# Preparing the image chunks of a depthwise convolution: one transpose and a DRAM round trip in place of four weighed copies and four transposes

## The chip, the cores and the metric

The kernel runs on all 8 cores of one Trainium2 chip. Each core works on two of the sixteen images, and no core talks to another. The time is device microseconds of the slowest core. TensorE is the matrix engine, VectorE, ScalarE and GpSimd compute element by element, SyncE (SP in the profile) issues most DMAs.

## What is computed

Two residual layers on x of shape (16, 384, 32, 32), in f32. Both begin with a group norm over 32 groups of 12 channels.

```python
# layer 0: attention, 12 heads of 32, over the 1024 pixels of an image
x = x + attention(group_norm(x), qkv_w, proj_w, proj_b)
# layer 1: depthwise 11x11 convolution
d = relu(1 - |weight_coord - grid|.sum(axes) / radius)   # (4 points, 11, 11): four "tents"
kernels = weights @ d                                     # (384, 11, 11): per channel a mix of 4 tents
x = x + depthwise_conv(group_norm(x), kernels, pad=5)
```

The convolution kernels of all 384 channels are mixes of the same four tents. So the kernel weighs the normalised image of a channel with that channel's four weights, and then a matmul sums over (point, pixel) against a table of the shifted tents.

## The kernel before

**Tiling.** Channels are on the 128 partitions, in CT = 3 tiles. An image has 32 x 32 = 1024 pixels. Attention runs over 6 passes (two images, three groups of four heads) of 16 steps each, 96 steps in all (`LAST`); a step has four score matmuls of 512 columns on TensorE (L1043), four exponentials on ScalarE (L1283), the products with the values (`acc_o`, L1058) and, at times, the denominator sums (`acc_d`, L1070). The row maxima of a later pass are taken by further matmuls (L1022) that VectorE reduces (L1539). GpSimd adds up the probabilities (L807) until step 84, VectorE after that.

**The convolution.** An image is cut into 24 chunks, (b, c): four rows of one channel tile. For each chunk four stages follow each other.

- `weigh` (ScalarE L1230, GpSimd L1371): normalise the 128 pixels and scale them with the channel's weight for each of the four points, two points on each of the two engines, into `zw`, a ring of four slots. GpSimd runs a tiny operation (`pool_carrier`, L1368) ahead of its two.
- `turn` (L1098): four 128 x 128 transposes on TensorE, one for each block of eight pixel columns (`ACROSS` = 4), into one PSUM bank. Afterwards (point, pixel) is on the partitions.
- `turn_out` (VectorE L1594, ScalarE L1315): one copy of 512 columns from PSUM into `z`, a ring of three slots that lies in `stage`.
- `conv` (L1118): four f32 matmuls against `tent`, each 117 to 252 columns wide (each is two records in the trace). One or two chunks add up in a "window" of a PSUM bank, which VectorE then adds to the image (`outputs`, L1605), and SyncE stores a channel tile when it is done (L963, L970).

**Order.** `schedule()` writes one list, `ORDER`, and every engine runs its own share of it in that order. Side work is placed at steps (`place`, `spread`), and `woven()` merges it with the scores by a cost table. In the first image 20 chunks (`CONV_BESIDE`) are placed beside attention from step 82.5 (`CONV_FROM`). Then follow chunk 20, the second image's six projection tiles (L1153, nine matmuls each), chunk 21, the second image's group norm for layer 1, chunks 22 and 23, and the second image's 24 chunks. The norm is a chain: statistics on VectorE, group mean by matmul (L1081), deviation on ScalarE, variance by matmul (L1086, L1088), power on GpSimd, shift on ScalarE (L1212), then the weights times scale and shift (L1223, L1224), for which the first `weigh` waits.

**A round trip that is there already.** For each attention half the softmax denominators are written to DRAM (L957, 8 KB) and read back, each of the four heads' rows repeated over 32 partitions (L959, 256 KB), into `rden`, which GpSimd's divide (L1385) reads:

```python
sp.dma_start(rden[:], den_rows.unsqueeze(1).to_broadcast([HG, D, QN])).then_inc(den_back, 16)
```

## Time and profile before

| | |
|---|---|
| Median of 3 runs | 533.51 us (533.18 to 534.43) |
| Profiled execution | 533.33 us |
| Its span on the slowest core (core 3) | 531.5 us (8 cores: 528.3 to 531.5) |
| TensorE busy | 513.4 us, 97% |
| VectorE, ScalarE, GpSimd busy | 374.4, 310.4, 395.1 us |
| DMA | 35.08 MB, 24.4% of 16 engines on SyncE's queue |

The span is the time from the first to the last instruction on a core. The chain of waits is followed back from the last instruction: at each step to what released it. PE is TensorE, PEld its weight loads, DVE VectorE, ACT ScalarE, POOL GpSimd, SP SyncE, and SPq a DMA issued by SyncE. The DMA share is the mean busy share of the core's 16 DMA engines.

### The profile page before, as it was taken

How to read it: one execution, taken by the hardware profiler on the slowest of the kernel's cores; microseconds unless marked ns; L12 is line 12 of the kernel's file. 1: busy time of each engine (PE TensorE's matmuls, PEld its weight loads, DVE VectorE, ACT ScalarE, POOL GpSimd, SP SyncE). 2: the span in 40 equal slices, each digit the busy share in tenths (PEclk: the TensorE clock that was granted, in tenths of full speed). 3: DMA queues.
4: the chain of work that ended last, by engine and by line, in shares of the span. 5: the costliest groups of instructions: out<-in, count | busy, mean ns of one | idle time of the engine just before them, and what ended most of it. 6: DMA issues, size and time to landing. Idle time of an engine off the chain costs nothing.

```text
span 531.5 us, 8478 instructions; the slowest of 8 cores (528.3 to 531.5 us)
## 1 busy us (share of the span) xinstructions
PE 513.4 (97%) x2878; PEld 345.9 (65%) x2878; DVE 374.4 (70%) x631; ACT 310.4 (58%) x603; POOL 395.1 (74%) x310
## 2 busy tenths in 40 slices
PE   5979999999999999999999999999999999998997
PEld 5868655644565456677665666544467776787997
DVE  3689996676766777656587668777765678674654
ACT  2811665678665665667656645566877687406450
POOL 5510499989999789999997996799997454317560
PEclk9999999999999999999999999999999999998999
DMA  7381381015500253006070005410000101301111
GB/s 221 89 196 41 121 193 46 2 60 123 135 6 9 74 120 81 1 2 190 23 167 22 1 22 120 108 35 1 22 3 21 41 2 60 120 0 41 41 41 40
DMA packets 21027, 35.08 MB, mean 66 GB/s; under 512 B 7224, under 2 KB 9720, under 8 KB 20984
## 3 DMA queue, kind: packets, MB, share of 16 engines
q1 hardware_dynamic: 20840, 34.15, 24.4%
q10 hardware_dynamic: 144, 0.39, 0.4%
q8 instruction: 23, 0.38, 0.3%
q14 instruction: 20, 0.16, 0.1%
HBM read 12.23 MB, written 3.24 MB: 29 GB/s over the span
## 4 chain that ended last, share of the span: by engine, by line
PE 76%; DVE 9%; DMA 6%; SPq 4%; ACT 2%; issue 2%; POOL 1%; ACTq 0%; DVEq 0%; POOLq 0%
PE acc_o L1058 14%; PE side L1118 9%; PE side L1043 8%; PE side L1022 8%; DVE halfmax L1539 7%; PE side L1010 6%; PE score_t L1043 5%; PE score_t L1022 4%; PE acc_d L1070 4%; SPq L940 3%; PE side L1153 3%; PE score_t L1098 2%; DMA qp<-maxrow 2%; PE score_t L1153 2%; PE side L1098 2%
## 5 line engine op out<-in xcount | busy, mean ns | idle before, releaser
L1539 DVE TENSOR_REDUCE halfmax<-side 128x1 f32<-128x512 f32 x236 | 155.5, 682 | 57.7 <-PE side L1022 57.0
L807 POOL TENSOR_TENSOR probsum<-probsum,probs 128x1024 f32<-128x1024 f32 x72 | 170.4, 2433 | 0.0
L1283 ACT ACTIVATE probs<-side 128x512 f32<-128x512 f32 x232 | 132.0, 601 | 56.4 <-PE side L1043 54.5
L807 POOL TENSOR_TENSOR probsum<-probs 128x1024 f32<-128x1024 f32 x48 | 114.0, 2406 | 51.5 <-ACT probs L1283 51.5
L1022 PE MATMUL side<-kp,qp 96*128 96x512 f32 x236 | 96.1, 418 | 2.5 <-DMA qp<-stage 1.9
L1043 PE MATMUL side<-qp,kp 97*128 97x512 f32 x232 | 93.4, 410 | 0.8 <-DMA qp<-maxrow 0.4
L1539 DVE TENSOR_REDUCE halfmax<-score_t 128x1 f32<-128x512 f32 x121 | 80.8, 681 | 17.2 <-PE score_t L1022 17.1
L1058 PE MATMUL acc_o<-probs,v 128*32 128x512 f32 x768 | 92.3, 598 | 0.0
L1283 ACT ACTIVATE probs<-score_t 128x512 f32<-128x512 f32 x121 | 72.2, 601 | 33.4 <-PE score_t L1043 32.0
L1022 PEld LDWEIGHTS side<-kp,qp 96*128 96x128 f32 x236 | 44.4, 189 | 36.6 <-issue 19.6
L1118 PE MATMUL side<-tent,stage 128*128 128x182 f32 (+5 forms) x288 | 55.5, 337 | 0.0
L1043 PEld LDWEIGHTS side<-qp,kp 97*128 97x128 f32 x232 | 43.8, 189 | 14.2 <-DVE halfmax L1539 2.5
L1043 PE MATMUL score_t<-qp,kp 97*128 97x512 f32 x121 | 50.7, 419 | 1.5 <-DMA qp<-maxrow 0.9
L1118 PEld LDWEIGHTS side<-tent,stage 128*128 128x128 f32 x288 | 49.6, 195 | 3.6 <-issue 0.8
L1022 PE MATMUL score_t<-kp,qp 96*128 96x512 f32 x121 | 49.2, 415 | 1.0 <-DMA kp<-zw 0.8
L1058 PEld LDWEIGHTS acc_o<-probs,v 128*32 128x32 f32 x768 | 19.9, 109 | 44.4 <-issue 31.5
L1368 POOL TENSOR_TENSOR pool_carrier<-halfpow 128x1 f32<-128x1 f32 x48 | 12.5, 260 | 33.5 <-PE side L1098 17.2
L1022 PEld LDWEIGHTS score_t<-kp,qp 96*128 96x128 f32 x121 | 22.7, 189 | 15.6 <-issue 6.3
L1230 ACT ACTIVATE zw<-v,wshift,wscale 128x128 f32<-128x128 f32 x48 | 20.4, 484 | 16.0 <-PE score_t L1098 11.3
L1043 PEld LDWEIGHTS score_t<-qp,kp 97*128 97x128 f32 x121 | 22.9, 189 | 9.1 <-issue 2.1
L1070 PE MATMUL acc_d<-probsum,ones_s 128*32 128x512 f32 x208 | 27.1, 593 | 0.3 <-DVE probsum L807 0.3
L1539 DVE TENSOR_REDUCE halfmax<-acc_d 128x1 f32<-128x512 f32 x27 | 18.5, 685 | 8.7 <-PE acc_d L1022 8.7
(187 smaller groups left out, 784.0 us busy)
## 6 DMA issues: line engine op xcount, KB each, us to landing
qp<-stage SPq DMA_DIRECT2D x72, 128.0 KB, 2.4
kp<-zw SPq DMA_DIRECT2D x69, 128.0 KB, 2.4
rden<-den_rows SPq DMA_DIRECT2D x11, 256.0 KB
attn<-in_x SPq DMA_DIRECT2D x4, 512.0 KB, 4.5
y_first<-in_x SPq DMA_DIRECT2D x6, 256.0 KB, 5.9
y_first<-in_x SPq DMA_DIRECT2D x3, 512.0 KB, 6.8
out_y<-y_first SPq DMA_DIRECT2D x3, 512.0 KB, 2.7
v<-in_x SPq DMA_DIRECT2D x3, 512.0 KB, 5.6
```

The lines of the kernel that those rows point to most:

```text
L807: e.tensor_tensor(total, before, probs[:, u % PROB_RING, heads, :], ALU.add).then_inc(done, 1)
L1010: mm = pe.matmul(ps[:], w[:, ct, col:col + P], xn[:, ct, q:q + QN], start=(ct == 0 and part == 0), stop=(ct == CT - 1 and part == 2))
L1022: pe.matmul(ps[:], qp[0:3 * D, s, t // MT, j, t % MT * P:(t % MT + 1) * P], kp[0:3 * D, s, j, keys * QN:(keys + 1) * QN], start=True, stop ...
L1043: pe.matmul(ps[:], kp[0:3 * D + 1, s, j, t * P:(t + 1) * P], qp[0:3 * D + 1, s, qc, j, :], start=True, stop=True).then_inc(st_full, 1)
L1058: mm = pe.matmul(acc_o[D * j:D * j + D, :], v[:, t, h * D:(h + 1) * D], probs[:, u % PROB_RING, j, :], start=(t == 0), stop=(t == KT - 1), ...
L1070: mm = pe.matmul(acc_d[D * j:D * j + D, :], ones_s[:], sums[SUM_HOMES[w]][:, j, :], start=(DEN_FIRST[w] % KT == 0), stop=(last % KT == KT ...
L1098: mm = pe.transpose(ps[:, at * P:(at + 1) * P], blocks[:, at], ident_s[:])
L1118: mm = pe.matmul(part, z[:, slot, h, :], tent[:, ys_in, xs_in], start=(first and h == 0), stop=(last and h == ACROSS - 1), skip_group_chec ...
L1153: mm = pe.matmul(ps[:], w[:, g, cols], at, start=(g == 0 and part == 0), stop=(g == GROUPS - 1 and part == 2))
L1230: act.activation(zw_p, rows, ACT.Identity, bias=shift_p, scale=scale).then_inc(act_weighed, 1)
L1283: act.activation(probs[:, u % PROB_RING, j, :], side[BANK["scores", u, j]][:], ACT.Exp, scale=SCALE).then_inc(exp_done, 1)
L1539: dve.tensor_reduce(halfmax[:, half, col, keys:keys + 1], side[BANK["smax", a, k]][:], AX.X, ALU.max).then_inc(smax_read, 1)
```

## The change

41 of the 48 chunks take a new way. ScalarE normalises the chunk once, 128 columns (`scale`). TensorE makes one transpose of it. VectorE or, for every third chunk, ScalarE copies the 128 x 128 result to `turned_z` (`turn_out`). SyncE writes it to DRAM, 64 KB (`z_out`), and reads it back once for each of the four points, 256 KB with the points as the outermost dimension (`z_in`), into a ring of six slots. GpSimd multiplies the 512 columns by the weights (`weigh`), into `z`, now a ring of four slots. The convolution matmuls are as before; the table of tents and the weights are laid out for the new order of the partitions (point, row, column).

Seven chunks of the second image (`DIRECT`) stay off the round trip: ScalarE scales them and repeats the result four times by a 512-column copy (`repeat`), TensorE makes four transposes, and VectorE multiplies by the weights out of PSUM (`weigh_out`).

The norm loses its last link, the scaled weights. The chunks start at step 85.5, 15 of them are placed beside attention, chunks 15 and 16 come before the projections, chunks 17 to 19 stand between the projections, the parts of the norm and what follows. The transposes of a chunk are placed seven chunks ahead of its convolution (three for a direct one), its read five ahead. `xn_hi` and `xn_lo` share their room with the new ring. A few constants of the cost table and of other placements differ too (`MAX_RATE` 4.12 to 4.1, `READ_LAG` 0.18 to 0.22, `PACK_EARLY` 1.4 to 1.9, and others of that size). The weights are loaded later.

```diff
-Z_RING = 3
-Z_ON_ACT = ((0, 0, 1), (0, 0, 0))
+Z_RING = 4
+SPREAD_RING = 6
 ZW_RING = 4
-POOL_POINTS = 2
+DIRECT = (0, 5, 8, 13, 16, 19, 21)
+DIRECT_AHEAD = 3
+COPIES = 3
+TURN_AHEAD = 7
+IN_AHEAD = 5
+WEIGH_AHEAD = 1
+SCALED_RING = 4
+TURNED_RING = 6
+Z_ON_ACT = ((0, 0, 1), (0, 0, 1))
...
+def direct(b, c):
+
+    return b == BATCHES - 1 and c in DIRECT
+
+
+def turn_place(b, c):
+
+    order = sorted(range(CHUNKS), key=lambda n: (n - (DIRECT_AHEAD if direct(b, n) else TURN_AHEAD), n))
+    return CHUNKS * b + order.index(c)
+
+
+def moved_count(b, c):
+
+    return sum(not direct(n // CHUNKS, n % CHUNKS) for n in range(CHUNKS * b + c))
...
+    def turns_until(n, images):
+
+        keys = [m - (DIRECT_AHEAD if direct(*divmod(m, CHUNKS)) else TURN_AHEAD) for m in range(CHUNKS * images)]
+        return sum(key <= n for key in keys) - 1
...
     def turned(b, c):
-        return [("turn", b, c), ("turn_out", b, c)]
+        if direct(b, c):
+            return [("repeat", b, c), ("turn", b, c), ("weigh_out", b, c)]
+        return [("turn", b, c), ("turn_out", b, c), ("z_out", b, c)]
...
+    def conv(b, c, images):
+
+        n = CHUNKS * b + c
+        jobs = ended(b, c - 1)
+        last = turns_until(n, images)
+        for at in upto("turn", last, images):
+            jobs += [("scale",) + to for to in upto("scale", turn_place(*at) + 1, images)]
+            jobs += turned(*at)
+        jobs += [("z_in",) + at for at in upto("z_in", n + IN_AHEAD, images) if not direct(*at)]
+        jobs += [("weigh",) + at for at in upto("weigh", n + WEIGH_AHEAD, images) if not direct(*at)]
         jobs += [("conv", b, c)]
...
     start = CONV_FROM
-    spread(start - 5, start, weigh_first(0))
-    spread(start, LAST, [job for c in range(CONV_BESIDE) for job in conv(0, c)])
+    place(start - 10, ("load_w",))
+    each = (LAST - start) / CONV_BESIDE
+    for n in range(CHUNKS):
+        at = start + min(n, CONV_BESIDE) * each + max(n - CONV_BESIDE, 0) * LATE_EACH
+        for name, lead in zip(("scale", "turn", "z_in", "weigh"), LEADS):
+            if at - lead < LAST + (TURN_LATE if name != "weigh" else 0):
+                for to in upto(name, n, 1):
+                    place(at - lead, *(turned(*to) if name == "turn" else [(name,) + to]))
+        if n < CONV_BESIDE:
+            place(at, *ended(0, n - 1), ("conv", 0, n))
...
-    for c in range(CONV_BESIDE, CONV_LAST):
-        order += conv(0, c)
-    for i in range(CT * QC):
+    order += conv_to(CONV_FIRST, 1)
+    for i in range(CT):
         order += project(1, i)
-    for c in range(CONV_LAST, CONV_NORM):
-        order += conv(0, c)
-    order += norm_y(1) + weigh_first(1)
-    for c in range(CONV_NORM, CHUNKS):
-        order += conv(0, c)
-    for c in range(CHUNKS):
-        order += conv(1, c)
+    order += conv_to(CONV_LAST, 1)
+    for i in range(CT, CT * QC):
+        order += project(1, i)
+    order += conv_to(CONV_NORM, 1)
+    first, rest = norm_y(1)[:2], norm_y(1)[2:]
+    order += first + conv_to(CONV_NORM + 1, 1) + rest + conv_to(CONV_NORM + 2, 1) + conv_to(CHUNKS * BATCHES, 2)
     return order, placed
...
-CONV_FROM = 82.5
-CONV_BESIDE = 20
-CONV_LAST = 21
-CONV_NORM = 22
+CONV_FROM = 85.5
+CONV_BESIDE = 15
+LEADS = (4.7, 3.7, 2.2, 1.7)
+CONV_LAST = 16
+CONV_FIRST = 17
+TURN_LATE = 0
+LATE_EACH = 0.55
+CONV_NORM = 18
...
+        scaled = [later[:, P * n:P * n + P] for n in range(SCALED_RING)]
+        turned_z = [later[:, P * n:P * n + P] for n in range(SCALED_RING, SCALED_RING + TURNED_RING)]
+        copies = [spread_home[:, C + QN * n:C + QN * n + QN] for n in range(SPREAD_RING, SPREAD_RING + COPIES)]
+        spread_z = [spread_home[:, QN * n:QN * n + QN] for n in range(SPREAD_RING)]
+        convw_s = spread_home[:, QN * SPREAD_RING:QN * SPREAD_RING + C].rearrange("q (t c) -> q t c", t=CT)
+        z_rows = nc.dram_tensor("z_rows", (BATCHES * CHUNKS, P // POINTS, QN), F32, kind="Internal").ap()
...
+            def z_out(b, c):
+
+                sp.wait_ge(turned_ready[z_on_act(b, c)], z_count(b, c))
+                n = moved_count(b, c) % TURNED_RING
+                sp.dma_start(z_rows[CHUNKS * b + c].rearrange("q (h c) -> (q h) c", c=P), turned_z[n]).then_inc(z_written[n], 16)
+
+            def z_in(b, c):
+
+                n = moved_count(b, c)
+                sp.wait_ge(z_written[n % TURNED_RING], 16 * (n // TURNED_RING + 1))
+                if n >= SPREAD_RING:
+                    sp.wait_ge(z_weighed, n - SPREAD_RING + 1)
+                sp.dma_start(spread_z[n % SPREAD_RING],
+                             z_rows[CHUNKS * b + c].unsqueeze(0).to_broadcast([POINTS, P // POINTS, QN])).then_inc(z_landed[n % SPREAD_RING], 16)
...
             def turn_chunk(b, c):
 
                 ps = bank_of(pe, ("turn", b, c))
-                pe.wait_ge(pool_weighed, (b * CHUNKS + c + 1) * POOL_POINTS)
-                pe.wait_ge(act_weighed, (b * CHUNKS + c + 1) * (POINTS - POOL_POINTS))
-                blocks = zw[:, c % ZW_RING].rearrange("c h y p x -> c h (y p x)")
-                for at in range(ACROSS):
-                    mm = pe.transpose(ps[:, at * P:(at + 1) * P], blocks[:, at], ident_s[:])
+                n = turn_place(b, c)
+                rows = scaled[n % SCALED_RING]
+                if direct(b, c):
+                    pe.wait_ge(copies_ready, direct_count(b, c) + 1)
+                    for h in range(ACROSS):
+                        mm = pe.transpose(ps[:, h * P:(h + 1) * P], copies[direct_count(b, c) % COPIES][:, h * P:(h + 1) * P], ident_s[:])
+                else:
+                    pe.wait_ge(scaled_ready, n + 1)
+                    mm = pe.transpose(ps[:, 0:P], rows, ident_s[:])
                 mm.then_inc(turned, 1)
...
+            def scale_chunk(b, c):
+
+                n = turn_place(b, c)
+                if n % CHUNKS == 0:
+                    act.wait_ge(gn_step[1], GN_LINKS[1] * (b + 1))
+                if n == 0:
+
+                    for j in range(HG):
+                        act.wait_ge(packed[j], PACKED * ALL)
+                if n >= SCALED_RING:
+                    act.wait_ge(turned, n - SCALED_RING + 1)
+                form = "c (h y x) -> c h y x" if direct(b, c) else "c (y x h) -> c h y x"
+                act.activation(scaled[n % SCALED_RING].rearrange(form, h=ACROSS, x=BLOCK_X), chunk_rows(b, c), ACT.Identity,
+                               bias=shift[1][:, 0:1], scale=rstd[1][:, 0:1]).then_inc(scaled_ready, 1)
+
+            def repeat_chunk(b, c):
+
+                n = direct_count(b, c)
+                act.wait_ge(scaled_ready, turn_place(b, c) + 1)
+                if n == 0:
+                    act.wait_ge(convw_loaded, 16)
+                if n >= COPIES:
+                    act.wait_ge(turned, turn_place(BATCHES - 1, DIRECT[n - COPIES]) + 1)
+                rows = scaled[turn_place(b, c) % SCALED_RING].rearrange("c (h q) -> c h q", h=ACROSS)
+                act.copy(copies[n % COPIES].rearrange("c (h p q) -> c h p q", h=ACROSS, p=POINTS),
+                         rows.unsqueeze(2).to_broadcast([P, ACROSS, POINTS, P // ACROSS])).then_inc(copies_ready, 1)
...
-                wait_weigh(pool, b, c)
-                pool.tensor_tensor(pool_carrier[:, c:c + 1], halfpow[:], halfpow[:], ALU.add)
-                for p in range(POOL_POINTS):
-                    rows, zw_p, scale, shift_p = weighed(b, c, p)
-                    pool.tensor_scalar(zw_p, rows, scale, shift_p, ALU.mult, ALU.add).then_inc(pool_weighed, 1)
+                n = moved_count(b, c)
+                if n == 0:
+                    pool.wait_ge(convw_loaded, 16)
+                pool.wait_ge(z_landed[n % SPREAD_RING], 16 * (n // SPREAD_RING + 1))
+                if CHUNKS * b + c >= Z_RING:
+                    pool.wait_ge(conv_full, CHUNKS * b + c - Z_RING + 1)
+                part = spread_z[n % SPREAD_RING].rearrange("q (h c) -> q h c", c=P)
+                pool.tensor_tensor(z[(CHUNKS * b + c) % Z_RING], part, convw_s[:, c // CHUNKS_CT].unsqueeze(1).to_broadcast([P, ACROSS, P]),
+                                   ALU.mult).then_inc(z_weighed, 1)
...
-                dve.tensor_copy(z[:, c % Z_RING], side[BANK["turn", b, c]][:].rearrange("q (h c) -> q h c", c=P)).then_inc(z_ready[0], 1)
+                dve.wait_ge(turned, turn_place(b, c) + 1)
+                if n >= TURNED_RING:
+                    dve.wait_ge(z_written[n % TURNED_RING], 16 * (n // TURNED_RING))
+                dve.tensor_copy(turned_z[n % TURNED_RING], side[BANK["turn", b, c]][:, 0:P]).then_inc(turned_ready[0], 1)
+
+            def weigh_out(b, c):
+
+                n = CHUNKS * b + c
+                dve.wait_ge(turned, turn_place(b, c) + 1)
+                dve.wait_ge(conv_full, n - Z_RING + 1)
+                dve.wait_ge(convw_loaded, 16)
+                part = side[BANK["turn", b, c]][:].rearrange("q (h c) -> q h c", c=P)
+                dve.tensor_tensor(z[n % Z_RING], part, convw_s[:, c // CHUNKS_CT].unsqueeze(1).to_broadcast([P, ACROSS, P]),
+                                  ALU.mult).then_inc(z_direct, 1)
...
-    points = np.arange(P) // BLOCK_X % POINTS
+    points = np.arange(P) // (P // POINTS)
```

## Rows read from the trace of the kernel before

**Rows 1.** The page of the slowest core: its span, and part 1.
```profile
span 531.5 us, 8478 instructions; the slowest of 8 cores (528.3 to 531.5 us)
...
PE 513.4 (97%) x2878; PEld 345.9 (65%) x2878; DVE 374.4 (70%) x631; ACT 310.4 (58%) x603; POOL 395.1 (74%) x310
```

**Rows 2.** Busy time by stretch (columns in the first line), beside attention and in the last stage.
```profile
core 3: us, PE busy (x) PEld busy (x) DVE busy (x) ACT busy (x) POOL busy (x), PEclk, DMA share, GB/s
400.00:452.00 52.00, 52.00 (x350) 36.79 (x348) 36.84 (x43) 38.20 (x81) 28.32 (x58) 1.00 0.09 32
...
490.00:528.60 38.60, 38.49 (x255) 36.74 (x253) 22.71 (x38) 14.05 (x32) 16.75 (x48) 1.00 0.09 37
```

**Rows 3.** The chain that ended last, in order of time: start us, us, what.
```profile
383.45 1.85 PE acc_o L1058 x16
...
390.89 1.85 PE acc_o L1058 x16
...
411.27 1.85 PE acc_o L1058 x16
413.13 0.86 PE acc_d L1070 x8
...
414.42 0.44 PE score_t L1098 x4
...
415.09 1.50 PE side L1118 x8
...
421.26 1.85 PE acc_o L1058 x16
...
424.21 0.99 PE side L1118 x8
...
426.12 1.40 PE side L1118 x8
```

**Rows 4.** Instructions that touch `zw`: ns min/median/max, first and last start, forms.
```profile
L1098 PE MATMUL side<-ident_s,zw x84: 270/272/421, 390.0 to 524.3; 128*128 128x128 f32 x84
...
L1230 ACT ACTIVATE zw<-y_first,wshift,wscale x48: 481/496/537, 374.2 to 459.1; 128x128 f32<-128x128 f32 x48
L1371 POOL TENSOR_SCALAR zw<-y_first,wscale,wshift x48: 442/448/1425, 377.8 to 453.9; 128x128 f32<-128x128 f32 x48
```

**Rows 5.** Groups by form (busy us, mean ns), and GpSimd's divide (ns min/median/max).
```profile
L1594 DVE COPY stage<-score_t 128x512 f32<-128x512 f32 x23 | 15.7, 684 | 8.6 <-PE score_t L1098 8.6
L1315 ACT COPY stage<-side 128x512 f32<-128x512 f32 x4 | 2.4, 594 | 0.0
...
L1385 POOL TENSOR_TENSOR attn<-attn,rden x12: 1272/1302/1954, 117.6 to 464.6; 128x512 f32<-128x512 f32 x12
```

**Rows 6.** DMA issues by line: count, KB each, median us to landing.
```profile
kp<-zw SPq DMA_DIRECT2D x69, 128.0 KB, 2.4
rden<-den_rows SPq DMA_DIRECT2D x11, 256.0 KB
...
den_rows<-den_flat SPq DMA_DIRECT2D x11, 8.0 KB, 1.4
```

**Rows 7.** Instructions in order of time: issue of one such read, and its reader.
```profile
406.60 0.54 SPq L959 DMA_DIRECT2D rden<-den_rows  x1
...
411.43 1.28 POOL L1385 TENSOR_TENSOR attn<-attn,rden 128x512 f32<-128x512 f32 x1 [0.76 <-DMA rden<-den_rows]
```

**Rows 8.** Busy time by stretch: this read, a load (458.8 to 463.8), a store.
```profile
407.80:410.80 3.00, 3.00 (x20) 2.71 (x18) 2.23 (x3) 3.00 (x8) 2.87 (x6) 1.00 0.24 87
461.80:462.80 1.00, 1.00 (x9) 0.98 (x7) 1.00 (x4) 0.00 (x0) 0.00 (x0) 1.00 1.00 410
483.80:484.40 0.60, 0.53 (x4) 0.29 (x4) 0.28 (x2) 0.60 (x3) 0.60 (x2) 1.00 0.94 389
```

**Rows 9.** Instructions in order of time: from the last projection through the norm.
```profile
475.62 0.39 PE L1153 MATMUL side<-w_lo,wproj_hi 128*128 128x512 f32 x1
...
478.06 0.35 PE L1081 MATMUL score_t<-mv,gavg_s 128*128 128x3 f32 x2
...
479.06 0.38 PE L1088 MATMUL side<-dev,gavg_s 128*128 128x3 f32 x2 [0.42 <-ACT dev L1205]
...
480.65 0.29 ACT L1212 ACTIVATE shift<-gmean,rstd 128x1 f32<-128x1 f32 x1 [1.64 <-POOL rstd L1362]
```

**Rows 10.** Busy time by stretch, after the norm; PEclk is the granted clock.
```profile
482.00:484.00 2.00, 0.92 (x7) 0.74 (x8) 1.20 (x2) 2.00 (x6) 2.00 (x7) 1.00 0.30 123
484.00:486.00 2.00, 1.61 (x11) 1.41 (x9) 1.19 (x3) 2.00 (x6) 2.00 (x7) 0.76 0.37 147
486.00:488.00 2.00, 2.00 (x10) 2.00 (x10) 0.24 (x1) 1.00 (x3) 2.00 (x7) 0.50 0.00 0
488.00:490.00 2.00, 2.00 (x14) 1.96 (x13) 0.83 (x2) 0.88 (x2) 1.68 (x5) 0.88 0.00 0
```

**Rows 11.** Instructions in order of time: VectorE's last operation.
```profile
528.53 0.59 DVE L1605 TENSOR_TENSOR v<-acc_d,v 128x416 f32<-128x416 f32 x1 [1.76 <-PE acc_d L1118]
```

163 lines of the change are left out of this document (74 added, 89 removed).

## The prediction

> **What bounds the kernel now.** I read the page first: one span of 531.5 us, TensorE busy 97% of it [rows 1]. An average over stages says little, so the next view is busy time by stage. From 400 to 452 us, where convolution chunks run beside the last attention steps, TensorE is busy 52.00 of 52 us, VectorE 36.8, ScalarE 38.2 and GpSimd 28.3; from 490 to 528.6 us, where only convolution is left, TensorE has 38.49 of 38.6 [rows 2]. "Busy" can hide latency, so I checked it against the chain of waits in order of time. Two attention steps with three chunks run from 411.27 to 421.26, 9.99 us. Their pieces are four transposes at 0.44 per chunk, a convolution at 0.99, 1.40 or 1.50, sixteen product matmuls 1.85, the denominator 0.86, and eight score matmuls at 0.23 to 0.24 [rows 3]. They add up to 1.85 + 0.86 + 1.87 + 3 x (0.44 + 1.35 to 1.50), about 10 us: nothing but TensorE. So both stages are bound by the sum of TensorE's work, and a transpose taken away there is worth its slot. The exception is the second norm. After the last projection matmul (slot at 475.62, next instruction due 475.85) come the statistics, the group mean at 478.06, the shift at 480.65 [rows 9], and a stretch in which TensorE is busy 0.92 and 1.61 of 2 us and then runs at 0.50 of its clock, 1.2 GHz, before it returns to 2.4 GHz [rows 10].
>
> **What the change takes away.** *Transposes.* 41 of 48 chunks have one transpose in place of four. Four take 0.44, so one is 0.11, and 41 x 0.33 = 13.5 us leaves TensorE. A single transpose may show more of its length than its share of four; one lasts 0.27 [rows 4], so the bound on the other side is 41 x 0.16 = 6.6 us back. I take 0.11, as the groups of four stand between convolutions without a gap [rows 3]. *Weighing on two engines.* 96 activations of 0.48 to 0.50 and 96 GpSimd operations of 0.45 go [rows 4], with 48 carriers, in return for 48 scale activations of the same size (0.49), seven 512-wide copies on ScalarE (0.59) and 41 GpSimd multiplies of 512 columns. Nearest row for the multiply: 1.30 us, at worst 1.95 [rows 5]. GpSimd then needs 1.3 us per moved chunk where TensorE needs 1.35 + 0.11, so it stays behind; even at 1.95 us, 17 of them in the second image are 33 us under some 50 us of TensorE. VectorE's copy shrinks from 512 columns (0.68) [rows 5] to 128, bounded by 0.2 and 0.68. All these lie beside TensorE, whose cover is large [rows 2]; without that cover the seven copies would cost 4 us.
>
> **What it moves.** Chunks start at step 85.5 in place of 82.5, and 15 of them are placed beside attention in place of 20. A pair of steps without chunks took 7.44 us (383.45 to 390.89) where its TensorE pieces are 1.85 + 0.86 + 16 x 0.235 = 6.5 [rows 3]. So the 1.75 pairs that lose their filler cost 1.75 x 1.0 = 1.7 us of idle TensorE; bounds 0 and 3. Before the last projection ends there are now 24 single transposes (2.6 us) for 23 groups of four (10.1), and 17 convolutions for 21 (four fewer: one of 1.40, three of 1.50, 5.9 us). The last projection then ends at 475.85 - 7.5 - 5.9 + 1.7 = 464.2, if only TensorE decides. Seven convolutions of the first image are kept for the norm. One stands between the two group-mean matmuls, which delays the second by about 1 us, and shift to first scaled chunk is as long as before: from the end of the last projection 2.2 to the mean, 1.8 for the convolution and the matmul, 1.9 to the shift [rows 9], 0.49 for the scale: 6.4 us, in which TensorE does three convolutions. Idle time there is about 2 us, for 2.4 us and 1.7 us of slow clock before: about 2 us gained.
>
> SyncE gets 83 new DMAs, and waits for a copy or a landed DMA ahead of each. Behind them in its queue stand the last row-maximum DMA, the denominator's round trip and the stores. Of these only the round trip has a reader soon, and its divide has some 10 us before the projections need it. Cost nothing; 3 us if that cover is gone. The small retunings of placements and rates I set at nothing, with 1 us either way.
>
> **What it adds: the round trip.** A moved chunk is written to DRAM (64 KB) and read back four-fold (256 KB), with the four points as the outermost dimension of the source. The kernel before has one transfer of this very form: the denominators, 256 KB, four rows repeated, on the same queue [rows 6]. It is issued at 406.60 and its reader starts at 411.43 [rows 7]. In between, in 407.8 to 410.8, the DMA share is 0.24 and the rate 87 GB/s, while full-width loads show share 1.00 and 410 GB/s, and a store 389 GB/s [rows 8]. So such a read keeps a quarter of the engines full, and not all of them a quarter full: 87 GB/s on 0.24 is 362 GB/s on 1.00, about the rate of a full engine. Its length is 262 KB at a quarter of 410 GB/s = 2.56 us at least, and 3.0 us by its own rate. With the start and the end hidden behind a neighbour I take 2.7; bounds 2.56 and 3.1. The write is spread wide: 64 KB at 410 = 0.16 us of every engine, landing between 1.4 and 2.4 us after issue [rows 6].
>
> No row shows two such reads in flight, so whether the next one takes the same quarter or another is the open term. I take the same: same shape, same queue, and nothing in the program names another. Then each moved chunk costs that quarter 2.7 + 0.16 = 2.86 us, twice what TensorE needs for it. The Trainium skill, "DMA: Bandwidth & Descriptors", section "Why a DMA increments its semaphore by 16 and not by 1", says that a DMA is split over the largest number of engines up to 16 that divides both sides' slowest dimension, and on this path always the lowest-numbered ones; by that rule a leading broadcast of four stays on four engines, the same for every chunk. The trace agrees with the four (share 0.24); no run here shows which four.
>
> *Beside attention* the chunks are 0.7 step apart. A pair of steps with them is 1.85 + 1.87 + 2.86 x 1.46, about 7.9 us without and 8.8 with a denominator, so 2.8 to 3.1 us per chunk: the quarter is just full. The denominators' read (2.7) and a store (512 KB, 1.35) come on top, the lead of 2.2 steps (8.8 us) leaves 3 us after start 1.2, read 2.7, landing 0.6 and multiply 1.3. I take 2 us late; bounds 0 and 8 (at 3.1 us each). *In the second image* the first read can be issued 6.4 + 0.9 (transpose and copy) + 2.0 (write) = 9.3 us after the last projection. It starts 1.2 later [rows 7, 8], then come 17 reads and writes and three stores: 17 x 2.86 + 3 x 1.35 = 52.7 us. TensorE's own work there is 24 x 1.35 + 17 x 0.11 + 7 x 0.44 = 37 us and hides in it. After the last read: landing 0.6, multiply 1.3, last convolution 0.99, and from its end to the span's end 3.0 (528.53 to 531.5) [rows 11].
>
> **Sum (forecast).** 464.2 + 2 + 9.3 + 1.2 + 52.7 + 0.6 + 1.3 + 1.0 + 3.0 = 535.3 us of span. The profiled run took 533.33 us for its span of 531.5, 1.8 more, and the median of the runs is 533.51, the same within 0.2. So 537.1 us. Own range: with 2.56 us per read, no delay beside attention and nothing else late, 464.2 + 10.5 + 17 x 2.72 + 4.0 + 5.9 + 1.8 = 532.6; with 3.1 us and 8 us late, 550.
>
> **Rival A, faster: successive reads take different engines.** Then the quarter is no queue, and TensorE's sum decides: 464.2, convolutions 17 to 23 (9.8), the second image 37.3, norm matmuls 0.5, 2 us idle, 3.0 at the end: 516.8, with 1.8 it is 518.6 us. For it: TensorE bounds everything today [rows 2, 3], and three quarters of the DMA engines are idle in such a read [rows 8]. Against it: it needs something that moves a transfer of equal shape to other engines, of which no row shows a trace. It decides as soon as a chunk's read and write cost under 1.9 us of their queue: (49.6 of TensorE after the last projection - 10.5 - 4.0 - 2.9) / 17. With single transposes at their full 0.27 it gives 523.
>
> **Rival B, much slower: the waits also lower the clock.** In the forecast's tail TensorE works 37 of 53 us, with a pause ahead of most moved chunks. The clock fell to 0.50 after a stretch in which TensorE was busy 0.92 and 1.61 of 2 us [rows 10]. Should it stay at 1.2 GHz for much of the tail, a moved chunk costs 2 x 1.46 = 2.9 us, as long as its read, and each of the seven direct ones 3.6 us on top of that: up to 25 us more, half of it hidden. Together with reads at 3.0 us that gives 548 to 560 us, taken as 552. Against it: 70% busy is more than the 0.92 of 2 us, and pauses would be 1 to 1.5 us each.
>
> **How the numbers follow.** Forecast 0.60, rival A 0.28, rival B 0.12. The predicted time is the forecast's, 537. The range must reach into both rivals: 517 to 551. It is wide as it holds both signs; the forecast's own range is 532.6 to 550. The measurement tells about 0.2% (1.07 us) from no change: faster holds rival A and a sliver of the forecast's lower end, 0.31; within 0.2% another part of that end, 0.09; slower the rest, 0.60.
>
> **What the profile after would show.** Right: transposes 41 x 0.11 where 41 x 0.44 stood; DMA share near a quarter, not above, without a break through the second image, reads landing 2.7 to 3 us apart; GpSimd's multiply waiting for DMA and TensorE's convolution waiting for GpSimd, in total some 15 to 20 us; last projection ending near 466. Rival A: DMA share above 0.4 in the tail, convolutions without waits. Rival B: granted clock near 0.8 from 480 us on. Wrong altogether would be a multiply over 2.5 us, or waits of TensorE for ScalarE's scale at every chunk.

## The result, and the profile after

| | before | after |
|---|---|---|
| Median (runs) | 533.97 us (533.18 to 535.68, 4) | 563.29 us (562.67 to 563.85, 4) |
| Ratio to before, 95% interval | | 1.0544 (1.0514 to 1.0575) |
| Profiled execution, its span | 533.33, 531.5 us | 562.82, 561.0 us (core 4; cores 555.3 to 561.0) |
| Start of the last projection matmul | 475.62 | 487.31 |
| From there to the span's end | 55.9 | 73.7 |

The changed kernel is 29.3 us slower. Executions that are over 1.5% longer than the fastest of their kernel, or in which half of the cores run at a lower clock, are left out of all medians and ranges. The forecast was 537.1 us, and the range ended at 551. The tail behind the last projection was forecast at 69.1 us and took 73.7. The last projection was forecast at 466.2 and came at 487.31. So 21 us of the miss lie before the second image's norm, in the part for which the forecast had two microseconds, and 4.6 behind it. (The forecast's 466.2 is the end of that matmul's slot, 0.2 us after its start.) Over the eight cores the last projection starts between 482.8 and 487.6 us, median 485.9, where it was 474.1 to 477.2 before, median 475.1.

The page, against [rows 1]:

```profile
span 561.0 us, 8278 instructions; the slowest of 8 cores (555.3 to 561.0 us)
PE 513.3 (92%) x2755; PEld 337.4 (60%) x2755; DVE 364.1 (65%) x625; ACT 295.7 (53%) x564; POOL 395.2 (70%) x207
PE   5989999999999999999999999999879885987676
PEclk9989999999999999999999999999979897999999
L1466 POOL TENSOR_TENSOR stage<-spread_home 128x512 f32<-128x512 f32 x41 | 55.6, 1358 | 82.8 <-DMA spread_home<-z_rows 74.9
z_rows<-zw SPq DMA_DIRECT2D x41, 64.0 KB, 6.0
```

TensorE is busy as long as before (513.3 us against 513.4), although it issues 123 fewer matmuls. That is a trap of this row: a matmul at half the clock counts as busy for twice the time. The 82.8 us for which GpSimd stood idle before its 41 multiplies, 74.9 of them for the reads, point to the place. The write of 64 KB takes 6.0 us to land in the median, where the forecast had 1.4 to 2.4.

Busy time by stretch of core 4, columns as in [rows 2]; the first row has its counterpart there, the second reaches from step 80 to the last projection, the last two are in the second image's chunks:

```profile
400.00:452.00 52.00, 44.71 (x250) 29.88 (x250) 32.39 (x36) 28.73 (x58) 22.97 (x16) 0.90 0.29 93
383.00:487.31 104.31, 87.45 (x458) 57.67 (x457) 61.12 (x85) 48.62 (x99) 48.10 (x31) 0.90 0.33 104
500.00:520.00 20.00, 14.18 (x82) 12.12 (x80) 5.96 (x13) 5.89 (x13) 6.99 (x6) 1.00 0.35 127
528.00:530.00 2.00, 1.28 (x8) 0.92 (x7) 0.82 (x2) 0.84 (x2) 1.26 (x1) 1.00 0.24 84
```

Beside attention TensorE is busy 44.71 of 52 us, at a granted clock of 0.90, where it was 52.00 of 52 at 1.00 [rows 2]. Up to the last projection it stands idle 16.9 us of 104.3. No engine is near full in any of these stretches. The last row is the plainest sight of the limit: GpSimd has waited for a read and TensorE is busy 1.28 of 2 us, while the DMA share is 0.24 and the rate 84 GB/s, about that of a single such read in [rows 8].

The tail as GpSimd sees it (start us, us, instruction, in brackets the idle time before it and its releaser):

```profile
505.46 1.27 POOL L1466 TENSOR_TENSOR stage<-spread_home 128x512 f32<-128x512 f32 x1 [1.55 <-DMA spread_home<-z_rows]
508.06 1.26 POOL L1466 TENSOR_TENSOR stage<-spread_home 128x512 f32<-128x512 f32 x1 [1.33 <-DMA spread_home<-z_rows]
510.82 1.27 POOL L1466 TENSOR_TENSOR stage<-spread_home 128x512 f32<-128x512 f32 x1 [1.49 <-DMA spread_home<-z_rows]
514.82 1.27 POOL L1466 TENSOR_TENSOR stage<-spread_home 128x512 f32<-128x512 f32 x1 [2.73 <-DMA spread_home<-z_rows]
519.35 1.27 POOL L1466 TENSOR_TENSOR stage<-spread_home 128x512 f32<-128x512 f32 x1 [3.27 <-DMA spread_home<-z_rows]
```

Undisturbed, the reads land 2.60 and 2.76 us apart, the forecast's 2.7. Twice the distance is 4.0 and 4.5 instead.

Beside attention the same view of SyncE's queue shows what the forecast had set at nothing:

```profile
396.04 0.43 SPq L1015 DMA_DIRECT2D den_rows<-den_flat  x1
401.95 0.52 SPq L1017 DMA_DIRECT2D rden<-den_rows  x1
402.52 0.51 SPq L1037 DMA_DIRECT2D spread_home<-z_rows  x1
...
443.86 0.48 SPq L1015 DMA_DIRECT2D den_rows<-den_flat  x1
450.90 0.52 SPq L1017 DMA_DIRECT2D rden<-den_rows  x1
452.04 0.52 SPq L1037 DMA_DIRECT2D spread_home<-z_rows  x1
```

The denominators' write of 8 KB is issued at 396.04. SyncE can issue the read back (L1017) only when it has landed, and does so at 401.95, 5.9 us later; the second time it is 7.0 us, where 1.4 us was the median before [rows 6]. All that time nothing else leaves SyncE's queue, the next chunk's read among it. Over the eight cores the two waits are between 5.3 and 7.7 us, and from 401 to 403 us the DMA share of core 4 is 0.06: the quarter runs dry. The chain of waits of core 4 (start us, us, what) goes straight through it:

```profile
395.67 0.33 SPq L1029
...
396.04 5.90 DMA den_rows<-den_flat
...
401.95 0.52 SPq L1017
...
402.52 7.25 DMA spread_home<-z_rows
...
409.83 1.94 POOL stage L1466
```

The chunk's read is issued at 402.52, right behind the denominators' read in the same quarter, and lands 7.25 us later. TensorE, without a chunk to convolve, falls idle and then to the lower of its two clocks (columns as above):

```profile
408.00:412.00 4.00, 1.02 (x5) 0.57 (x5) 1.99 (x3) 2.08 (x4) 1.93 (x1) 0.81 0.30 102
412.00:416.00 4.00, 4.00 (x12) 3.37 (x13) 0.00 (x0) 0.45 (x1) 1.27 (x1) 0.50 0.26 97
```

Busy 1.02 of 4 us, and then 4.00 of 4 at 0.50, that is 1.2 GHz.

The denominators' write is not the only one that SyncE stands for. Ahead of a chunk's read it waits for that chunk's own write (L1037, for `z_rows`): 43.3 us in 19 waits on core 4, of which 10.6 us lie before the last projection.

### The profile page after: what moved, and what is told of

The parts are those of the page before. It is cut to its first block, busy times and chain, and to the rows that moved or that the text cites. A ratio compares the mean times of both kernels' runs of the same rounds, so it can differ in the third digit from the quotient of the medians.

```text
span 561.0 us, 8278 instructions; the slowest of 8 cores (555.3 to 561.0 us)
## 1 busy us (share of the span) xinstructions
PE 513.3 (92%) x2755; PEld 337.4 (60%) x2755; DVE 364.1 (65%) x625; ACT 295.7 (53%) x564; POOL 395.2 (70%) x207
## 4 chain that ended last, share of the span: by engine, by line
PE 66%; issue 15%; POOL 9%; DMA 4%; DVE 3%; ACT 2%; SPq 1%; POOLq 0%; ACTq 0%; DVEq 0%
PE acc_o L1137 13%; PE side L1101 10%; PE side L1122 8%; POOL stage L1466 7%; PE side L1089 6%; PE score_t L1101 5%; PE score_t L1122 4%; PE side L1204 4%; PE acc_d L1149 3%; PE side L1238 2%; PE side L1072 2%; PE score_t L1238 2%; DVE halfmax L1635 2%; PE score_t L1089 2%; DMA spread_home<-z_rows 1%
## 5 line engine op out<-in xcount | busy, mean ns | idle before, releaser
L1377 ACT ACTIVATE probs<-side 128x512 f32<-128x512 f32 x224 | 128.6, 601 | 53.5 <-PE side L1122 51.6
L1466 POOL TENSOR_TENSOR stage<-spread_home 128x512 f32<-128x512 f32 x41 | 55.6, 1358 | 82.8 <-DMA spread_home<-z_rows 74.9
L1635 DVE TENSOR_REDUCE halfmax<-score_t 128x1 f32<-128x512 f32 x127 | 85.2, 681 | 28.7 <-PE score_t L1101 28.6
L1122 PE MATMUL side<-qp,kp 97*128 97x512 f32 x224 | 90.7, 413 | 0.0
L1204 PE MATMUL side<-tent,stage 128*128 128x182 f32 (+5 forms) x288 | 60.5, 358 | 17.0 <-POOL stage L1466 15.3
L1204 PEld LDWEIGHTS side<-tent,stage 128*128 128x128 f32 x288 | 51.5, 205 | 25.3 <-POOL stage L1466 20.5
L1101 PE MATMUL score_t<-kp,qp 96*128 96x512 f32 x127 | 52.9, 422 | 0.4 <-ACT probs L1377 0.3
L1101 PEld LDWEIGHTS score_t<-kp,qp 96*128 96x128 f32 x127 | 24.1, 191 | 19.6 <-issue 9.7
L879 DVE TENSOR_TENSOR probsum<-probsum,probs 128x1024 f32<-128x1024 f32 x16 | 23.9, 1511 | 10.8 <-ACT probs L1377 10.8
L1377 ACT ACTIVATE probs<-acc_d 128x512 f32<-128x512 f32 x38 | 22.8, 600 | 14.9 <-PE acc_d L1122 12.2
```

Source lines behind the costliest of these rows:

```text
L879: e.tensor_tensor(total, before, probs[:, u % PROB_RING, heads, :], ALU.add).then_inc(done, 1)
L1101: pe.matmul(ps[:], qp[0:3 * D, s, t // MT, j, t % MT * P:(t % MT + 1) * P], kp[0:3 * D, s, j, keys * QN:(keys + 1) * QN], start=True, stop ...
L1122: pe.matmul(ps[:], kp[0:3 * D + 1, s, j, t * P:(t + 1) * P], qp[0:3 * D + 1, s, qc, j, :], start=True, stop=True).then_inc(st_full, 1)
L1204: mm = pe.matmul(part, z[slot][:, h], tent[:, ys_in, xs_in], start=(first and h == 0), stop=(last and h == ACROSS - 1), skip_group_check=True)
L1377: act.activation(probs[:, u % PROB_RING, j, :], side[BANK["scores", u, j]][:], ACT.Exp, scale=SCALE).then_inc(exp_done, 1)
L1466: pool.tensor_tensor(z[(CHUNKS * b + c) % Z_RING], part, convw_s[:, c // CHUNKS_CT].unsqueeze(1).to_broadcast([P, ACROSS, P]), ALU.mult).t ...
```

## The experiments

**The theory.** Every read of 256 KB with the points outermost falls on the same quarter of the DMA engines. In the second image this sets the time directly, about 2.75 us for each read. Beside attention it acts by two further ways. Small writes, which the theory takes to be spread over all engines, wait behind reads in the quarter. And SyncE, which stands for them in order, holds back the next read, so that the quarter runs dry after it was crowded. **The rivals:** that the round trip itself is too long or GpSimd's multiply too slow; that the number of DMAs on SyncE's queue is the cost; that the order of GpSimd's queue or the direct chunks are.

### The same read spread over all engines

```diff
-                             z_rows[CHUNKS * b + c].unsqueeze(0).to_broadcast([POINTS, P // POINTS, QN])).then_inc(z_landed[n % SPREAD_RING], 16)
+                             z_rows[CHUNKS * b + c].unsqueeze(1).to_broadcast([P // POINTS, POINTS, QN])).then_inc(z_landed[n % SPREAD_RING], 16)
...
-    points = np.arange(P) // (P // POINTS)
+    points = np.arange(P) % POINTS
```

The partition is now pixel x 4 + point; the tables, the weights and the direct chunks' copies follow. Sizes, counts and order of all work are those of the changed kernel.

> The changed kernel with one thing altered: the read back of a moved chunk has the 32 pixels as its outermost dimension and the four points inside (partition = pixel x 4 + point; tables, weights and the direct chunks' copies follow). Same bytes, same 2 KB pieces, same number of transfers. Theory Q (a read with four outermost stays on one quarter of the DMA engines, the same each time, and that queue sets the end): the read spreads over all engines, about 0.7 us each, the DMA share in a read is near 1, TensorE is bound by its own work again: 516 to 523 us. Rival W (the cost is the round trip's latency, SyncE's waits and GpSimd's waits, whatever the spread): within 2% of the changed kernel, 552 to 566 us.

Measured: 525.81 us (522.82 to 528.48), ratio to before 0.9846 (0.9789 to 0.9903). This is 37.5 us less than the changed kernel, from the order of two dimensions. It is 2.8 us above the expected range. The times of this kernel lie apart, two near 523 and two above 528, and in the trace its slowest core starts the last projection at 472.81, where the median of the eight is 464.9. Page, issues to landing, and the same stretch of the last stage:

```profile
span 526.4 us, 8278 instructions; the slowest of 8 cores (517.1 to 526.4 us)
PE 504.9 (96%) x2755; PEld 337.0 (64%) x2755; DVE 362.5 (69%) x625; ACT 295.4 (56%) x564; POOL 395.6 (75%) x207
...
spread_home<-z_rows SPq DMA_DIRECT2D x41, 256.0 KB, 3.6
z_rows<-zw SPq DMA_DIRECT2D x41, 64.0 KB, 2.3
```

```profile
500.00:520.00 20.00, 20.00 (x126) 19.16 (x125) 9.13 (x18) 5.46 (x14) 12.65 (x10) 1.00 0.58 187
```

TensorE is busy 20.00 of 20 us where it was 14.18, the DMA share goes up to 0.58, and the tail is 53.6 us. SyncE's waits for the chunks' writes shrink from 43.3 us to 8.1 (over the eight cores from 39.6 to 43.3 down to 8.1 to 13.3). With as many instructions on every engine, this leaves the spread of the read as the cause. GpSimd's multiply is about as long (1.40 us in the mean against 1.36), and the round trip has as many steps.

### Four reads of 64 KB

```diff
-                sp.dma_start(spread_z[n % SPREAD_RING],
-                             z_rows[CHUNKS * b + c].unsqueeze(0).to_broadcast([POINTS, P // POINTS, QN])).then_inc(z_landed[n % SPREAD_RING], 16)
+                for p in range(POINTS):
+                    sp.dma_start(spread_z[n % SPREAD_RING][p * (P // POINTS):(p + 1) * (P // POINTS)],
+                                 z_rows[CHUNKS * b + c]).then_inc(z_landed[n % SPREAD_RING], 16)
...
-                pool.wait_ge(z_landed[n % SPREAD_RING], 16 * (n // SPREAD_RING + 1))
+                pool.wait_ge(z_landed[n % SPREAD_RING], 16 * POINTS * (n // SPREAD_RING + 1))
```

> The changed kernel with the 256 KB read issued as four reads of 64 KB, one for each point, 32 rows each, layout as in the changed kernel. Theory Q: each spreads over all engines, so the quarter is no longer a queue; SyncE pays four issues of about 0.5 us per chunk, 2.1 us, under 2.75: 520 to 535 us. Rival W: the same waits and more issues, 563 us or more.

Measured: 533.85 us (531.63 to 538.91, 9 runs), ratio 1.0004 (0.9973 to 1.0035); tail 59 us. The layout and all else stay those of the changed kernel, and 29 us go. Four times as many DMAs on SyncE's queue (164 in place of 41) are cheaper than one on a quarter of the engines, so the mere number of DMAs wasn't the cost. It ends 8.0 us behind the kernel above. A likely reason, not tested by itself, is SyncE's own time: it takes 1.76 to 2.25 us to issue four, with 0.42 us for the write beside them, which is longer than the 1.46 us that TensorE needs for such a chunk.

### Two reads of 128 KB, two points outermost in each

```diff
-                sp.dma_start(spread_z[n % SPREAD_RING],
-                             z_rows[CHUNKS * b + c].unsqueeze(0).to_broadcast([POINTS, P // POINTS, QN])).then_inc(z_landed[n % SPREAD_RING], 16)
+                for p in range(2):
+                    sp.dma_start(spread_z[n % SPREAD_RING][p * (P // 2):(p + 1) * (P // 2)],
+                                 z_rows[CHUNKS * b + c].unsqueeze(0).to_broadcast([2, P // POINTS, QN])).then_inc(z_landed[n % SPREAD_RING], 16)
...
```

This asks which engines the reads take. If successive transfers rotated, two halves would run side by side on different engines and a chunk would be no dearer than before; if both start from the same engine, only two work for all of them.

> The changed kernel with the read issued as two reads of 128 KB, two points each (two outermost). If such reads always go to the same lowest engines, both halves of each chunk queue on two engines: DMA share 0.12 in a read, 5.5 us per chunk in place of 2.75, and about 41 x 2.75 = 110 us more, 650 to 690 us. Rival: successive reads of equal shape go to different engines; then two halves run side by side and the time stays near 563 us.

Measured, in one execution: 653.61 us, a ratio of about 1.22. GpSimd's multiplies in the second image, and a stretch of it:

```profile
594.45 1.26 POOL L1467 TENSOR_TENSOR stage<-spread_home 128x512 f32<-128x512 f32 x1 [4.14 <-DMA spread_home<-z_rows]
599.69 1.26 POOL L1467 TENSOR_TENSOR stage<-spread_home 128x512 f32<-128x512 f32 x1 [3.98 <-DMA spread_home<-z_rows]
605.10 1.26 POOL L1467 TENSOR_TENSOR stage<-spread_home 128x512 f32<-128x512 f32 x1 [4.14 <-DMA spread_home<-z_rows]
...
594.00:596.00 2.00, 0.23 (x1) 0.23 (x2) 0.00 (x0) 0.70 (x2) 1.26 (x1) 0.71 0.13 50
```

They are 5.24 and 5.41 us apart, twice the 2.60 to 2.76 of the changed kernel, for as many bytes. The DMA share in such a stretch is 0.13, an eighth of the engines, where it was 0.24. So the halves queue on the same two engines, and the next chunk's do too. The rule that the prediction took from the Trainium skill ("DMA: Bandwidth & Descriptors", section "Why a DMA increments its semaphore by 16 and not by 1": the largest number of engines up to 16 that divides the slowest dimension of both sides, always the lowest-numbered) is borne out in what can be seen here: halving the count of engines halves the rate (50 GB/s for 84), and the same ones serve again. Which numbers they have, no row shows.

### SyncE doesn't stand for the denominators' write

```diff
+            place(summed(x) + INVERT_STEPS + (1.2 if summed(x) > 78 else 0.01), ("den_read", x))
...
                 sp.dma_start(den_rows.rearrange("j (p n) -> (j p) n", n=HG * QN // P), den_flat[:]).then_inc(den_gathered, 16)
+
+            def read_den(x):
+
                 sp.wait_ge(den_gathered, 16 * (x + 1))
                 sp.dma_start(rden[:], den_rows.unsqueeze(1).to_broadcast([HG, D, QN])).then_inc(den_back, 16)
...
```

The wait and the read back are a job of their own, 1.2 steps later for the two trips that fall beside chunks.

> The changed kernel, with one order altered: in the last two denominators' round trips beside the chunks SyncE no longer waits on the spot for the 8 KB write (5.9 and 7 us to land, behind queued reads), but issues chunk transfers for 1.2 steps more and only then waits and reads back. Theory H (a large part of the delay beside attention comes from SyncE standing still for that write while the quarter runs dry): 3 to 5 us saved per trip, 553 to 558 us. Rival B (the quarter's bandwidth alone sets the delay): nothing gained, 562 to 564 us.

Measured: 557.74 us (557.28 to 558.67, 3 runs), ratio 1.0448 (1.0415 to 1.0481). SyncE's queue:

```profile
399.28 0.43 SPq L1016 DMA_DIRECT2D den_rows<-den_flat  x1
399.75 0.52 SPq L1041 DMA_DIRECT2D spread_home<-z_rows  x1
...
403.37 0.52 SPq L1041 DMA_DIRECT2D spread_home<-z_rows  x1
405.40 0.51 SPq L1021 DMA_DIRECT2D rden<-den_rows  x1
```

The chunk's read follows the write after 0.47 us in place of 6.5, and 5.6 us come back in the medians; the last projection starts at 484.21 in place of 487.31 on the slowest cores of the traces, and by the medians of the eight cores at 479.0 in place of 485.9. So the wait is real, but it is the smaller part of the 21 us ahead of the last projection.

### First image's reads as four, second image's single

```diff
-                sp.dma_start(spread_z[n % SPREAD_RING],
-                             z_rows[CHUNKS * b + c].unsqueeze(0).to_broadcast([POINTS, P // POINTS, QN])).then_inc(z_landed[n % SPREAD_RING], 16)
+                for p in range(POINTS if b == 0 else 0):
+                    sp.dma_start(spread_z[n % SPREAD_RING][p * (P // POINTS):(p + 1) * (P // POINTS)],
+                                 z_rows[CHUNKS * b + c]).then_inc(z_landed[n % SPREAD_RING], 16)
+                if b > 0:
+                    sp.dma_start(spread_z[n % SPREAD_RING],
+                                 z_rows[CHUNKS * b + c].unsqueeze(0).to_broadcast([POINTS, P // POINTS, QN])).then_inc(z_landed[n % SPREAD_RING], 16)
...
```

> The changed kernel, but the first image's reads are issued as four reads of 64 KB over all engines, the second image's stay as one read on a quarter. It parts the loss by stage. If, as the traces say, the first image's chunks bring the last projection about 21 us late, and the second image costs another 20 or so, this gives back the first part: last projection near 468 to 472, the second image unchanged at 73 us behind it: 543 to 548 us. Rival (the delay beside attention comes from GpSimd and SyncE waiting in order, not from the quarter): above 555 us.

Measured: 548.42 us (547.09 to 550.25), ratio 1.0284 (1.0241 to 1.0328). The last projection starts at 470.40, 16.9 us earlier than in the changed kernel (as much by the medians of the eight cores, 469.0 and 485.9), and the tail stays at 74.9 us. The time is 0.4 us above the expected range.

```profile
480.00:545.00 65.00, 45.38 (x259) 39.24 (x258) 19.03 (x37) 12.79 (x30) 22.77 (x19) 0.98 0.33 116
```

So the two halves of the loss are separate. Half of it arises beside attention and comes back there (14.9 of 29.3 us in the medians), and the tail has its own limit. This is the run that places the prediction's miss.

### Second image wholly direct

```diff
-DIRECT = (0, 5, 8, 13, 16, 19, 21)
+DIRECT = tuple(range(24))
```

> The changed kernel with all 24 chunks of the second image direct, none moved. The first image is as in the changed kernel. The quarter's queue is gone from the second image: from the last projection 9.8 + 24 x (1.35 + 0.44) + 2.5 + 3.0 = 58 us in place of 73.5: 546 to 550 us. If instead TensorE's work or ScalarE's chain set the tail, it stays at 561 or more.

Measured: 550.36 us (548.37 and 552.35), ratio 1.031 (1.0246 to 1.0373). It is the other half of the run above: the last projection is late (491.84), the tail 58.7 us, where 58 had been expected. There were two executions, and their median is 0.4 us above the expected range.

```profile
492.00:550.00 58.00, 53.98 (x352) 51.17 (x350) 31.59 (x56) 24.41 (x50) 5.72 (x6) 1.00 0.10 40
```

TensorE has 53.98 of 58 us again, and the DMA share is 0.10. The tail is bound by TensorE once no read stands in it, even though each chunk then has four transposes. The 491.84 is that of one slow core. Over the eight cores the last projection starts between 481.9 and 491.8, median 484.7, about as in the changed kernel (485.9).

### Spread read and no wait; then fewer direct chunks

The first kernel here joins the first experiment's edit and the wait's; the second has `DIRECT = (0,)` on top, so 23 of the second image's chunks take the round trip.

> The wide read (pixels outermost) together with the split denominators' trip. With wide reads the 8 KB write still took 3.1 us and SyncE stood for it, and the chunks beside attention still paused. Theory H: 2 to 5 us below the wide kernel's 525.8: 520 to 524 us. Rival: the write is not what holds the chunks, 524 to 528.

> As the wide read with the split trip, and only chunk 0 of the second image direct. With wide reads the six other direct chunks cost TensorE 6 x 0.33 = 2 us and save nothing, so this is 1 to 3 us faster than with seven. Rival: reads and GpSimd at 1.3 us each cannot feed 1.46 us of TensorE per chunk without the pauses that direct chunks give, 1 to 5 us slower.

Measured: 522.45 us (521.88 to 524.34, 3 runs), ratio 0.9782 (0.9745 to 0.9818), and 523.68 us (522.21 to 526.9), ratio 0.9818 (0.9773 to 0.9863). Taking the wait out of SyncE's queue is worth 3.4 us here by the medians, with the spread read, though the runs overlap (521.88 to 524.34 against 522.82 to 528.48). The first kernel lies in its expected range. The second doesn't: six chunks from direct to round trip gain nothing, although 6 x 0.33 us less of transposes were expected to show. Its trace fits the rival on record, that GpSimd and the reads can't feed TensorE as fast as this. From 500 to 516 us of the slowest cores TensorE is busy 14.92 of 16 us where the first kernel has 16.00, and GpSimd 13.47 where it has 9.20. This is read from one trace of each, and not tested by itself.

### GpSimd's order ahead of the norm

In the changed kernel GpSimd's queue has two multiplies between a divide and `w_lo`, for which the projections wait. GpSimd's row there:

```profile
464.80 1.26 POOL L1466 TENSOR_TENSOR stage<-spread_home 128x512 f32<-128x512 f32 x1 [1.50 <-DMA spread_home<-z_rows]
466.02 1.26 POOL L1481 TENSOR_TENSOR attn<-attn,rden 128x512 f32<-128x512 f32 x1
468.77 1.28 POOL L1466 TENSOR_TENSOR stage<-spread_home 128x512 f32<-128x512 f32 x1 [1.49 <-DMA spread_home<-z_rows]
472.94 1.27 POOL L1466 TENSOR_TENSOR stage<-spread_home 128x512 f32<-128x512 f32 x1 [2.89 <-DMA spread_home<-z_rows]
474.16 1.26 POOL L1516 TENSOR_TENSOR w_lo<-attn,w_hi 128x512 fp32r<-128x512 f32 x1
```

This looked like another few microseconds: `w_lo` starts right as the multiply of 472.94 is done, and TensorE waits for it. The edit moves the two multiplies behind it:

```diff
-            if at - lead < LAST + (TURN_LATE if name != "weigh" else 0):
+            if at - lead < LAST + (TURN_LATE if name != "weigh" else -1):
```

> The changed kernel with one difference in GpSimd's order: its multiplies for chunks 17 and 18 come behind the last heads' split of attention (w_lo) and the last divide, not ahead of them; nothing else moves. In the changed kernel's trace the split started at 474.16, right behind the multiply of 472.94, which had waited 2.9 us for its read, and the projections started at 475.5. Theory P (GpSimd's wait for a read holds the projections): the split starts about 4 us earlier, 557 to 560 us. Rival: the projections, or the quarter's queue behind them, take it back: within 1 us of 563.

Measured: 563.21 us (561.45 to 565.83, 5 runs), ratio 1.0547 (1.053 to 1.0565): nothing. On the slowest core the multiplies are gone from between the two, yet `w_lo` starts no earlier (core 6, span 564.0 us):

```profile
470.64 1.26 POOL L1466 TENSOR_TENSOR stage<-spread_home 128x512 f32<-128x512 f32 x1 [1.50 <-DMA spread_home<-z_rows]
471.86 1.26 POOL L1481 TENSOR_TENSOR attn<-attn,rden 128x512 f32<-128x512 f32 x1
474.81 1.26 POOL L1516 TENSOR_TENSOR w_lo<-attn,w_hi 128x512 fp32r<-128x512 f32 x1 [1.69 <-ACT w_hi L1428]
```

One core misleads here. Its divide comes 5.8 us later than that of core 4 above (471.86 for 466.02), but over all eight cores the divide is where it was (medians 466.6 and 466.2). `w_lo` follows it by 2.95 us in place of about 8, and starts 4.6 us earlier (medians 469.6 and 474.1), as the theory had it. So the two multiplies did hold `w_lo`. But the second `w_lo`, whose divide now waits for VectorE, gains 3.3 us, the last projection 1.4 (484.4 for 485.9), and the time nothing, as the recorded rival had it. Which wait takes back the rest isn't shown.

### The best version

Spread read, split wait and this order together:

> Wide read, split trip and the same order of GpSimd together, as a candidate for the best. If the order matters only while reads are slow, it gives 0 to 1.5 us on the 523.4 of wide with split: 521.5 to 524 us, about 2% below the kernel before. More than 2 us would say that the projections were held by GpSimd there too.

Measured: 522.58 us (521.9 to 524.59, 5 runs), ratio to before 0.9799 (0.9778 to 0.9819).

```profile
span 522.6 us, 8278 instructions; the slowest of 8 cores (514.9 to 522.6 us)
PE 503.9 (96%) x2755; PEld 336.1 (64%) x2755; DVE 364.2 (70%) x625; ACT 295.3 (57%) x564; POOL 397.3 (76%) x207
```

```profile
383.00:468.65 85.65, 82.56 (x486) 53.46 (x485) 63.77 (x89) 51.27 (x106) 53.44 (x33) 0.98 0.42 130
```

It beats the kernel before by 2.0% (1.8 to 2.2) and the changed one by 40.7 us, though it can't be told from the version without the order edit (522.45). The row by stretch ends at its last projection and is the counterpart of 383.00:487.31 above. TensorE stands idle 3.1 us in place of 16.9, 13.8 less, and is busy 4.9 us less at a granted clock of 0.98 in place of 0.90. Together that is the 18.7 us by which its last projection comes earlier on the slowest cores (20.5 by the medians of the eight, 465.4 and 485.9). The busy time thus also holds a price of the clock, at most 4.9 us here.

## Why the prediction was wrong

The direction was right and so was the mechanism, the quarter of the engines that every read shares. The time was 26 us out and beyond the range, because one term, lateness beside attention, was set at 2 us with bounds of 0 and 8. In order of its steps:

- **What bounds the kernel before, and the transposes** held. With the reads spread, TensorE has 20.00 of 20 us in the last stage, and the best version's last projection starts at 461.1 to 468.7 over the eight cores, median 465.4, against the 464.2 worked out from TensorE's sum. In the chain a single transpose takes 0.11 us, as taken.
- **The engines' own operations.** GpSimd's multiply took 1.27 us in the median and 1.36 in the mean (1.30 taken), the direct chunks' copy 0.633 (0.59). The scale activation took 0.61 to 0.63 in the median in place of 0.49. All are covered by other work once the reads are spread, so the forecast didn't hang on them.
- **SyncE's queue, "cost nothing; 3 us if that cover is gone"** is the first step that failed. The prediction asked who waits for the denominators' read, and not what is queued behind the wait for their write. Every chunk's read was. The run with the wait taken out puts this at 5.6 us. Two such trips lie beside chunks, and not one.
- **The write, "landing between 1.4 and 2.4 us"** failed too. It took 6.0 us in the median, because its share of the quarter waits behind the reads. With the reads spread it took 2.3, with four reads 1.7. The price came from rows in which no such read was ahead of it. The prediction reckoned slack only in the read's own lead of 8.8 us. The write goes out 1.5 steps ahead of its read (`LEADS`, 3.7 and 2.2), about 6 us at the prediction's 4 us a step, with the transpose and the copy to fit in too. A landing of 6.0 us uses that up, and SyncE then stands for it ahead of the read: 10.6 us before the last projection and 32.7 behind it on core 4. How much of this costs time by itself isn't shown.
- **Beside attention, "2 us late; bounds 0 and 8"** is the term that these two went into, and it was 21 us. The reckoning compared rates, 2.86 us of the quarter in 2.8 to 3.1, and called it just full. Fed by an engine that waits in order, this queue didn't run at that average: the 17 multiplies from 398.96 to 464.80 start 4.1 us apart in the mean, and the idle TensorE lost clock on top. The run with only the first image's reads issued as four gave 14.9 us back, the one without the wait for the denominators' write 5.6. How the rest divides between the quarter and the waits for the chunks' writes stays open.
- **The norm** held: first read 9.0 us after the last projection (9.3 taken), with the mean at 489.76 and the shift at 493.25.

The norm of the changed kernel, start us, us, instruction, to be held against [rows 9]:

```profile
487.31 0.40 PE L1238 MATMUL score_t<-w_lo,wproj_hi 128*128 128x512 f32 x1
489.76 0.35 PE L1160 MATMUL score_t<-mv,gavg_s 128*128 128x3 f32 x2 [0.66 <-DVE mv L1575]
493.25 0.29 ACT L1297 ACTIVATE shift<-gmean,rstd 128x1 f32<-128x1 f32 x1 [2.55 <-POOL rstd L1455]
494.99 1.27 SPq L1029 DMA_DIRECT2D z_rows<-zw  x3
496.54 0.52 SPq L1037 DMA_DIRECT2D spread_home<-z_rows  x1
```

- **The second image, 17 x 2.86 + 3 x 1.35** was short by 4.6 us of 69.1. Undisturbed steps were 2.60 to 2.76 us, as taken, but six of the fifteen from 505.46 on are 3.8 to 4.5 us, and the mean is 3.3. Writes and stores pass in this stretch, for which the forecast had 0.16 and 1.35 us each. But from 514 to 516 us the DMA share is 0.18, below the 0.24 of a single read, so the quarter wasn't always full. The reason for the long steps stays open.
- **Rival A (518.6 us)**, reads on different engines, was wrong of this kernel. But the kernels that spread each read measured 522.5 to 525.8, so its sum by TensorE came within 4 to 7 us of what the change had wanted. Its variant with single transposes at 0.27 should read 525.2 and not 523: 6.6 us on 518.6.
- **Rival B**, clock lowered by the waits, came in another place. The tail ran at 1.00, as argued against it. Beside attention and among the projections the clock was at 0.90 on average on the slowest core, and up to 4.9 us of TensorE's extra time stands there. It is the smaller part: core 6, at 0.97 on average up to its last projection, still came at 483.38. It should have been tied to the stage with the largest gaps, and with it the range's upper end.

## What to carry to other kernels

Ask of each DMA how many engines it can use, and put the long dimension outermost: here the same bytes in the same number of transfers cost 37.5 us more with four rows outermost than with 32. Where a narrow transfer is full, price every other DMA again, the smallest ones too, by its landing behind the narrow one, and list what its in-order issuer holds back while it waits. A resource reckoned as just full beside other work doesn't come at "about no delay": here 2.86 us were reckoned for a chunk and 4.1 went by, so work out the range with such a queue at about half as much again. And look at all cores before reading a cause from the slowest one, as the run on GpSimd's order shows.

## What was unexpected

An 8 KB write needed 5.9 and 7.0 us to land behind narrow reads, against 1.4 us in their absence, and a 512 KB load (`v` from `in_x`) 8.4 us in place of 5.6; the reading, not tested by itself, is that a transfer over all engines lands when its slowest one is done. Two transfers of half the size with two rows outermost took twice as long as one with four (5.24 to 5.41 us against 2.60 to 2.76). A 128 x 128 normalising activation on ScalarE took 0.61 to 0.63 us in the median where the weighing ones had taken 0.50, on operands of the same shape. The order in which it writes goes with it: for direct chunks (`form` in `scale_chunk`) it keeps the eight columns of a block together, and in the run with the second image wholly direct the same activation took 0.49.
